# Mixture-of-experts routing: router products one turn later on TensorE, normalisation on ScalarE

**Profiler page.** The page is one execution under the profiler, slowest core; times in us unless marked ns, Lnnn a source line. Parts: engine busy times, 40 slices in busy tenths (PEclk is TensorE's granted clock), DMA queues, the critical chain, the costliest instruction groups (busy, mean ns, idle before and its releaser), DMA issues. The chain is left out here.

```text
span 1405.2 us, 43668 instructions
## 1 busy us (share of the span) xinstructions
PE 1193.4 (85%) x15329; PEld 941.9 (67%) x15334; DVE 1102.5 (78%) x2811; ACT 726.8 (52%) x1748; POOL 631.9 (45%) x1044
## 2 busy tenths in 40 slices
PE   2899999997997778969999999869999999615857
PEld 2677777775886666757777777658888888512323
DVE  4788888873997886558888888759999998594976
ACT  1455555553442222225554555447777777486854
POOL 3677777764226661042222223045555555146326
PEclk9999999998999558989999999969999999957977
DMA  8999000000110115410000000000000000010003
GB/s 274 375 343 320 0 0 0 1 3 24 42 41 15 63 70 158 140 35 17 15 11 15 15 15 2 2 23 18 15 15 15 15 15 10 10 55 1 1 16 104
DMA packets 80782, 81.07 MB, mean 58 GB/s; under 512 B 5616, under 2 KB 77040, under 8 KB 80368
## 3 DMA queue, kind: packets, MB, share of 16 engines
q1 hardware_dynamic: 70704, 65.75, 14.4%
q0 software_dynamic: 3072, 8.39, 1.8%
q10 hardware_dynamic: 6912, 5.71, 1.2%
HBM read 31.87 MB, written 47.97 MB: 57 GB/s over the span
## 5 line engine op out<-in xcount | busy, mean ns | idle before, releaser
L498 DVE TENSOR_REDUCE l1x_neg_max<-l1x_scores 128x4 f32<-128x512 f32 x128 | 82.1, 684 | 19.4 <-PE l1x_scores L359 19.4
L498 DVE TENSOR_REDUCE l0a_neg_max<-l0a_scores 128x4 f32<-128x512 f32 x128 | 79.5, 684 | 20.7 <-PE l0a_scores L371 20.6
L807 POOL TENSOR_SCALAR_AFFINE_SELECT l0a_probs_t<-l0a_probs_t 128x512 f32<-128x512 f32 x128 | 95.3, 745 | 0.0
L135 POOL TENSOR_TENSOR l1a_var_eps<-l1a_mean_var,eps 128x1 f32<-128x1 f32 x32 | 6.1, 191 | 191.1 <-DVE l1a_mean_var L129 191.1
L794 POOL TENSOR_TENSOR l0a_by_sin<-l0a_qk,tables 128x256 f32<-128x256 f32 x64 | 57.2, 915 | 76.0 <-DVE l0a_qk L590 76.0
L498 DVE TENSOR_REDUCE l1a_neg_max<-l1a_scores 128x4 f32<-128x512 f32 x128 | 79.3, 681 | 7.2 <-PE l1a_scores L371 7.2
L513 DVE TENSOR_TENSOR l1a_probs_t<-l1a_probs_t,tables 128x512 f32<-128x512 f32 x128 | 82.3, 685 | 0.9 <-ACT l1a_probs_t L664 0.9
L664 ACT ACTIVATE l0a_probs_t<-l0a_scores 128x512 f32<-128x512 f32 x128 | 69.8, 613 | 21.7 <-PE l0a_scores L399 21.7
L664 ACT ACTIVATE l1a_probs_t<-l1a_scores 128x512 f32<-128x512 f32 x128 | 66.1, 603 | 21.7 <-PE l1a_scores L399 21.7
L794 POOL TENSOR_TENSOR l1x_by_sin<-l1x_qk,l_rope 128x256 f32<-128x256 f32 x64 | 45.0, 724 | 59.8 <-ACT l1x_qk L705 59.8
L664 ACT ACTIVATE l1x_probs_t<-l1x_scores 128x512 f32<-128x512 f32 x128 | 66.7, 637 | 1.2 <-PE l1x_scores L399 1.2
(11 more groups left out here) (400 smaller groups left out, 3989.8 us busy)
## 6 DMA issues: line engine op xcount, KB each, us to landing
rows_in<-zeros SPq DMA_DIRECT2D x16, 2048.0 KB, 17.4
l0f_xn<-rows_in SPq DMA_DIRECT2D x39, 128.0 KB, 2.2
rows_out<-l0f_y ACTq DMA_DIRECT2D x39, 128.0 KB, 1.8
l0x_c_t<-in_ctx_t SPq DMA_DIRECT2D x32, 128.0 KB, 2.1
l1x_c_t<-in_ctx_t SPq DMA_DIRECT2D x32, 128.0 KB, 2.1
out<-x_all SPq DMA_DIRECT2D x8, 512.0 KB, 2.9
x_all<-in_x SPq DMA_DIRECT2D x1, 3584.0 KB, 13.1
L_experts_sb<-in_L_experts SPq DMA_DIRECT2D x1, 2048.0 KB, 10.9
```

Source lines behind the costliest of these rows:

```text
L498: dve.tensor_reduce(neg_max[:, g, :], score_banks[g][:].rearrange("p (j s) -> p j s", j=4), axis=AX.X, op=ALU.max, negate=True).then_inc(m ...
L807: pool.affine_select(probs_t[:, g, :, :], probs_t[:, g, :, :], [[0, 4], [1, S]], ALU.is_ge, 0.0, base=0, channel_multiplier=-1).then_inc(z ...
```

**Timings so far.**

| what | value |
|---|---|
| median of 3 runs | 1403.44 us (1403.13 to 1408.24) |
| the profiled execution, its own time | 1406.93 us |
| its span in the trace | 1405.2 us |
| mean granted clock of TensorE over the span | 0.912 |
| busy share of TensorE, its weight loads, VectorE, ScalarE, GpSimd | 85%, 67%, 78%, 52%, 45% |
| routing, first normalisation to last count | from 458.9 to 526.0 us |
| tiles of the experts | from 533.0 to about 592 us |

**Task.**

```python
def _layernorm(x, axis=-1, eps=1e-05):
    m = jnp.mean(x, axis=axis, keepdims=True)
    v = jnp.var(x, axis=axis, keepdims=True)
    return (x - m) / jnp.sqrt(v + eps)

xt = layernorm(x).reshape(b * s, h)
logits = xt @ router_w + router_b
probs = jax.nn.softmax(logits, axis=-1)
gate = jnp.max(probs, axis=-1)
idx = jnp.argmax(probs, axis=-1)
out_all = jnp.einsum('th,ehd->ted', xt, expert_w) + expert_b[None, :, :]
e_out = jnp.take_along_axis(out_all, idx[:, None, None], axis=1)[:, 0, :]
y = gate[:, None] * e_out
```

**Patch.** The normalisation moves from VectorE to ScalarE, as `xn = rstd * x + offset`, with `offset = -mean * rstd` worked out by VectorE for two sequences at once, at the end of each second turn. ScalarE normalises sequence b + 1 ahead of the copy of sequence b. TensorE multiplies by the router's weights one turn later than before, right behind the transposes of the next sequence, and this now stands ahead of the counting products in its list. VectorE's work on the logits, the counting and the scatter come one turn later too. (The diff leaves out only where the semaphore `offset_done` is made.)

```diff
--- before.py
+++ after.py
@@ -1091,6 +1091,7 @@
         mean_var = sb("mean_var", [P, 4, 2])
         var_eps = sb("var_eps", [P, 4, 1])
         rstd = sb("rstd", [P, 4, 1])
+        offset = sb("offset", [P, 4, 1])
         xn = sb("xn", [P, ROW_BUFS, D])
         xn_t = sb("xn_t", [P, 2, KC, S])
         logits = sb("logits", [P, B, E])
...
-        periods = range(B + 4)
+        periods = range(B + 5)
@@ -1172,7 +1173,15 @@
                         last = pe.transpose(xn_bank[:, c * S:(c + 1) * S],
                                             xn[:, b % ROW_BUFS, c * P:(c + 1) * P], k.ident[:])
                     last.then_inc(xn_tp_done, 1)
-                b = t - 3
+                b = t - 2
+                if 0 <= b < B:
+                    pe.wait_ge(xn_t_done, b + 1)
+                    waits(pe, logits_done, b)
+                    for c in range(KC):
+                        last = pe.matmul(router_bank[:, 0:E], xn_t[:, b % 2, c, :], w_router[:, c, :],
+                                         start=c == 0, stop=c == KC - 1)
+                    last.then_inc(logits_p_done, 1)
+                b = t - 4
                 if 0 <= b < B:
                     pe.wait_ge(chosen_done, b + 1)
                     pe.wait_ge(before_done, b + 1)
@@ -1180,14 +1189,6 @@
                     pe.matmul(rank_bank[:, 0:E], earlier[:], chosen[:, b, :], start=True, stop=False)
                     pe.matmul(rank_bank[:, 0:E], ones[:], before[:, b % 2, :], start=False, stop=True
                               ).then_inc(rank_done, 1)
-                b = t - 1
-                if 0 <= b < B:
-                    pe.wait_ge(xn_t_done, b + 1)
-                    waits(pe, logits_done, b)
-                    for c in range(KC):
-                        last = pe.matmul(router_bank[:, 0:E], xn_t[:, b % 2, c, :], w_router[:, c, :],
-                                         start=c == 0, stop=c == KC - 1)
-                    last.then_inc(logits_p_done, 1)
             pe.wait_ge(before_done, B + 1)
             pe.wait_ge(slot_f_done, B)
             pe.matmul(rank_bank[:, 0:E], ones[:], before[:, B % 2, :], start=True, stop=True
@@ -1231,28 +1232,28 @@
                 dve.drain()
                 dve.bn_aggr(mean_var[:, b % 4, :], stats[:, b % 2, :]).then_inc(mean_done, 1)
 
+            def pair_offset(j):
+                pair = slice(2 * j % 4, 2 * j % 4 + 2)
+                dve.wait_ge(rstd_done, j + 1)
+                waits(dve, xn_done, 2 * j - 2)
+                dve.scalar_tensor_tensor(offset[:, pair, :], mean_var[:, pair, 0:1], -1.0, rstd[:, pair, :],
+                                         ALU.mult, ALU.mult).then_inc(offset_done, 1)
+
             for b in range(3):
                 statistics(b)
                 mean_and_variance(b)
+            pair_offset(0)
             dve.tensor_copy(before[:, 0, :], k.region[:]).then_inc(before_done, 1)
             dve.tensor_copy(earlier[:], k.earlier[:])
             dve.tensor_copy(ones[:], k.ones[:])
             dve.tensor_tensor(both_parts[:], k.ident[0:64, 0:1].broadcast_to([64, S]),
                               k.ident[0:64, 32:33].broadcast_to([64, S]), ALU.add)
             for t in periods:
-                b2, b3 = t - 2, t - 3
+                b2, b3 = t - 3, t - 4
                 if 0 <= b2 < B:
                     dve.wait_ge(logits_p_done, b2 + 1)
                     dve.tensor_tensor(logits[:, b2, :], router_bank[:, 0:E], router_bias[:],
                                       ALU.add).then_inc(logits_done, 1)
-                if t < B:
-                    dve.wait_ge(rstd_done, t // 2 + 1)
-                    waits(dve, xn_tp_done, t - ROW_BUFS + 1)
-                    if t >= ROW_BUFS:
-                        dve.wait_ge(scattered[t % ROW_BUFS], 16 * (t // ROW_BUFS))
-                    dve.tensor_scalar(xn[:, t % ROW_BUFS, :], x[:, t, :], mean_var[:, t % 4, 0:1],
-                                      rstd[:, t % 4, :], ALU.subtract, ALU.mult
-                                      ).then_inc(xn_done, 1)
                 if 0 <= b2 < B:
                     dve.wait_ge(logits_done, b2 + 1)
                     dve.max(top[:, b2, :], logits[:, b2, :]).then_inc(top_done, 1)
@@ -1286,6 +1287,8 @@
                     waits(dve, rank_done, b2)
                     dve.tensor_tensor(before[:, (b2 + 1) % 2, :], before[:, b2 % 2, :],
                                       chosen[:, b2, :], ALU.add).then_inc(before_done, 1)
+                if t % 2 == 1 and t + 1 < B:
+                    pair_offset((t + 1) // 2)
 
             steps = [0]
 
@@ -1354,7 +1357,18 @@
         def _(act):
             if act_first is not None:
                 act_first(act)
+            def normalise(b):
+                act.wait_ge(offset_done, b // 2 + 1)
+                waits(act, xn_tp_done, b - ROW_BUFS + 1)
+                if b >= ROW_BUFS:
+                    act.wait_ge(scattered[b % ROW_BUFS], 16 * (b // ROW_BUFS))
+                act.activation(xn[:, b % ROW_BUFS, :], x[:, b, :], ACT.Identity, bias=offset[:, b % 4, :],
+                               scale=rstd[:, b % 4, :]).then_inc(xn_done, 1)
+
+            normalise(0)
             for b in range(B):
+                if b + 1 < B:
+                    normalise(b + 1)
                 act.wait_ge(xn_tp_done, b + 1)
                 waits(act, logits_p_done, b - 1)
                 act.activation(xn_t[:, b % 2, :, :].rearrange("p c t -> p (c t)"),
```

More of the change, by code:

```diff
@@ L1130, in experts @@
         out_banks = [bank(f"out{i}") for i in range(2)]
-        (mean_done, eps_added, rstd_done, xn_done, xn_tp_done, xn_t_done, logits_p_done, logits_done,
+        (mean_done, eps_added, rstd_done, offset_done, xn_done, xn_tp_done, xn_t_done, logits_p_done, logits_done,
          top_done, best_done, shifted_done, exp_done, best_f_done, total_done, chosen_done, before_done, rank_done, slot_f_done,
@@ L1135, in experts @@
          out_done, y_done) = map(sem, (
-             "mean_done", "eps_added", "rstd_done", "xn_done", "xn_tp_done", "xn_t_done",
+             "mean_done", "eps_added", "rstd_done", "offset_done", "xn_done", "xn_tp_done", "xn_t_done",
              "logits_p_done", "logits_done", "top_done",
```

**Forecast.** Routing was taken as bound by VectorE waiting for the count behind the router product: 20 us over 25 turns, 2 us for five last turns, about 1 us at the start, plus 23 us, 1426 us, range 1417 to 1433.

**Outcome.** Run time went up by 1.6%.

| | before | after |
|---|---|---|
| median | 1403.89 us (1403.13 to 1408.24) | 1427.37 us (1425.92 to 1428.18) |
| the profiled execution, its own time | 1406.93 us | 1425.92 us |
| its span in the trace | 1405.2 us | 1424.0 us |
| routing, first statistics to last count read | 456.57 to 526.03, 69.5 us | 458.20 to 547.16, 89.0 us |
| 31 turns, first logits to last logits | 461.7 to 524.1, 62.4 us | 464.1 to 545.2, 81.1 us |

The kernel is slower: after to before is 1.0158, with a 95% interval of 1.0142 to 1.0173. The routing alone is 19.5 us longer in the two traces, whose spans differ by 18.8 us. They differ by more, 23.5 us; the profiled execution of before took 3 us more than its median.

A forecast was written before the change was run, and what follows sets the result against it.

The forecast's parts named there:

- this mechanism and its sign: Routing: VectorE stands still for a count queued behind a router product awaiting its logits read; slower by over 0.5%, chance 0.92.
- The length of a turn: Steady routing: one turn takes 2.8 us, 0.8 more than before, or 20 us over 25 turns.
- The first term: Routing turn: from VectorE's reading of the logits (L1246) to its slot reduction (L1262), 1.33 us.
- The second: Routing turn: from VectorE's slot reduction (L1262) to its next logits reading (L1246), 1.45 us, at most 0.1 idle.
- the old mark: VectorE's stretch from 482.38 to 483.83 us in the kernel before, taken as 1.45 us needed per turn.
- The last turns: End of the routing: five turns without statistics cost some 0.4 us more each, 2 us.
- The start: Start of the routing: the pipeline starts about 1 us later.
- The sum: Whole kernel: steady turns, last turns and later start add 23 us, giving 1426 us.
- The clock: TensorE in the routing: emptier per turn, so its clock stays at 1.2 GHz.
- The rival: Routing: the wait hides, turns take about 1.8 us, kernel 1398 us; no chance of its own stated.

**Why the prediction was right, and what in it was not.**

**The main cause.** The change made the kernel 1.58% slower because it put the counting products behind the router product in TensorE's list, while the router product waits for VectorE to empty the single router bank in that same turn. VectorE then stood idle 1.02 us in each of 30 turns, waiting for the count. With the two groups exchanged, and everything else of the change kept, the kernel took 1398.05 us instead of 1427.37 us, and VectorE waited for the count in two turns only, 0.3 us in all. With a second router bank and TensorE's order kept, it took 1403.21 us, which shows that the circle went through the bank. With the later router product alone, and the normalisation left on VectorE, it took 1423.69 us against 1405.36 us, so the normalisation on ScalarE is not the main cause. The prediction said this mechanism and its sign, and with 1426 us came close to the 1427.37 us measured.

The wait on the single bank can't just be dropped: the next product would overwrite logits that VectorE hasn't read. The Trainium skill, "PSUM — Partial Sum Buffer", section "PSUM bank collisions raise a hardware error", adds that two engines must be held apart by semaphores on one bank within the same 32 partitions, even where they touch other columns; no run here dropped the wait. The Trainium skill, "Perfetto Trace Analysis", section "Optimization Strategy", says that the same gap repeating on an engine that should be saturated can mean that there isn't enough SBUF or PSUM for the next tile. The trace agrees in part: the gap of 1.02 us stood in 30 turns, and with the second bank VectorE's waits for the count fell from 30.6 to 8.5 us. But exchanging the two groups, with the one bank kept, removed the gap more fully.

**The length of a turn.** The prediction put 1.33 us from VectorE's reading of the logits to its slot reduction, 1.45 us from there to the next reading, and 0.1 us for the offsets. That is 2.88 us; its 2.8 us come out only if the 0.1 us of idle time that it named is taken off. The trace has 1.38 us for the first, which was 0.56 us in the kernel before, and 1.27 us for the second in turns without offsets and 1.39 us in turns with them: 2.65 and 2.77 us. The first term was 0.05 us too small, mainly because 0.14 us and not 0.05 us passed from the end of the reading to the product's start. The second was 0.18 us too large, as these rows show, of the kernel before and then of the kernel after:

```profile
482.78 1.02 PE L1188 MATMUL l0f_router_bank<-L_router_sb,l0f_xn_t 128*128 128x8 f32 x4 [0.44 <-ACT l0f_xn_t L1360]
...
483.57 0.16 DVE L1287 TENSOR_TENSOR l0f_before<-l0f_before,l0f_chosen 128x8 bf16<-128x8 bf16 x1
...
483.83 0.17 DVE L1246 TENSOR_TENSOR l0f_logits<-l0f_router_bank,L_router_b_sb 128x8 f32<-128x8 f32 x1
```

```profile
489.95 0.16 DVE L1288 TENSOR_TENSOR l0f_before<-l0f_before,l0f_chosen 128x8 bf16<-128x8 bf16 x1
490.03 0.16 DVE L1255 TENSOR_TENSOR l0f_logits<-l0f_router_bank,L_router_b_sb 128x8 f32<-128x8 f32 x1
```

Before, the reading started 0.26 us behind the step ahead of it, right after the router product had ended at 483.80 us; after, where the product is long done, it starts 0.08 us behind. So the old mark held a wait for the product, which the new turn doesn't have. The offsets cost 0.12 us in every second turn, 0.06 us a turn. One of the 25 long turns took 3.08 us, with an idle time of 0.44 us on VectorE for which the profile names no other engine; with it the 25 turns took 68.1 us where 25 turns before take 50.3 us: 17.7 us more, and not 20.

**The last turns.** Five turns without statistics were to cost 0.4 us more each than before. They took 2.27 to 2.36 us, 1.4 us more in all, and not 2.

**The start.** One microsecond was expected for the deeper pipeline; from the first statistics to the first logits it was 5.9 us instead of 5.1 us, 0.8 us.

**The sum.** With the first turn, which has no count to wait for and took 1.6 us, 0.4 us less than before, the terms give 17.7 + 1.4 + 0.8 - 0.4 = 19.5 us; the traces have 19.5 us for the routing, where the prediction had 23. That is the step that was off, above all by the wait left in the long turn. The total came out near 1426 us by luck, because the medians differ by 23.5 us, 4 us more than the routing explains. No cause for these 4 us is shown. In the trace after, the stage begins 1.6 us later than before, ahead of any changed line. In the six profiles of this study it begins anywhere from 454.2 to 458.4 us, and 18 executions of the kernel before ranged from 1402.17 to 1407.82 us. The median of those 18 was 1405.36 us; against it the loss is 22.0 us. The four variants that were also measured, against the same median, lie 0.1 to 2.2 us higher than their routing explains.

**The clock** was expected to stay at 1.2 GHz in the routing, as TensorE got emptier per turn. It did: 0.50 before and after, with TensorE busy 78% and 59% of the time.

**The rival** forecast was that the wait hides, that a turn is then set by the busy time of GpSimd and of VectorE without the normalisation, about 1.8 us, and that the kernel takes 1398 us. It was wrong for this change. For the repaired form, with the count ahead of the router product, both numbers came out: a turn took 1.73 us in the mean and the kernel 1398.05 us. But the 1.8 us did not follow from the busy times: over the steady stretch before, VectorE was busy 1.81 us a turn with the normalisation of 0.42 us in it, 1.4 us without it, and GpSimd 1.44 us. What set the repaired turn was GpSimd's work with the gaps of 0.2 to 0.3 us ahead of its scatters, 3.53 us for two sequences. Its routing was 9.2 us shorter than before, and the kernel 7.3 us faster than the 1405.36 us of the kernel before, so that the agreement in the total is in part luck.

**What the norms did.** Moving the normalisation to ScalarE alone took the kernel from 1405.36 to 1408.76 us. It took an instruction of 0.42 us a turn off VectorE, but TensorE's loop of transposes, copy and router product still set the turn, and the copy, now behind the normalisation in ScalarE's list, came 0.14 us late in one turn of four. A gain came only where both halves were there and the circle was broken: 7.3 us with the count put first, 2.2 us with the second bank. The later router product with the count first and the norms left on VectorE was not tried, so how much of the gain needs the norms stays open.

**What to carry to other kernels.**

When an operation moves in an in-order list, look at what now stands behind it, and at what it waits for in the same turn: a product that waits for a reader, with that reader's own next input queued behind it, makes a circle that no engine's busy share shows. Put what the other engine needs first in front of what waits for that engine, or give the bank a twin; here the first was worth 29 us and the second 24 us against the changed kernel. When the busiest engines of a stage get emptier and the stage gets longer, look for such a circle rather than for a slow instruction.

**What the runs showed of the hardware that I had not expected.**

ScalarE's normalisation of 128x256 values, from SBUF to SBUF with a scale and an offset per partition, took 594 ns in the mean, against 418 ns for VectorE's form of it before, and 373 ns for ScalarE's plain copy of 128x256 values out of PSUM. The Trainium skill, "ScalarE: Activation LUTs", section "What ACT_TABLE_LOAD costs", gives 186 ns and 0.833 ns per element for such an instruction, and some 93 ns for each operand that is a value per partition; an estimate from it is 186 + 213 + 186 = 585 ns with two of them, and the trace agrees.

With the count put first GpSimd's work for two sequences took 3.53 us, eleven times in a row and without a wait for another engine: two scatters of rows took 2.0 us of it, the power for two sequences 0.72 us, the addition ahead of it 0.2 us, and most of the rest was two gaps of 0.2 and 0.3 us ahead of the scatters that the profile puts down to "issue". No run shortened this work, so what a shorter one would give is not shown.
